# An LSTM and a GRU over 128 steps: GpSimd builds a weight table in sixteen smaller operations, and the block products begin at step 36 instead of 28

## The chip, the cores and the metric

The kernel runs on one core of a Trainium2 chip. The metric is the device time of one execution in microseconds; three runs of the kernel before gave a median of 1211.89 (1211.66 to 1212.92). Durations below are from one profiled execution.

## What is computed

Two recurrent layers run one behind the other over 32 sequences of 128 steps with 512 features; each adds its input to its output.

```python
# layer 0: LSTM, h0 = cond, c0 = 0
a = x_t @ Wx + b + prev_h @ Wh            # 4 gates of 512
i, f, o, g = sigmoid(a_i), sigmoid(a_f), sigmoid(a_o), tanh(a_g)
next_c = f * prev_c + i * g
next_h = o * tanh(next_c)
x = x + hs                                # y in the kernel
# layer 1: GRU on y, vz, vr, vh = cond @ C + b
z = sigmoid(y_t @ W_z + h @ U_z + vz)
r = sigmoid(y_t @ W_r + h @ U_r + vr)
hh = tanh(y_t @ W + (r * h) @ U + vh)
h_new = (1 - z) * h + z * hh              # g in the kernel
out = y + h_new
```

## The kernel before

The kernel is written engine by engine, each with its own list of instructions and with waits on semaphores; what stands in a list is done in that order, and no scheduler changes it. One call of `tick(t, n, i)` per engine is a step t from 0 to 128. In step t the LSTM does its step t and the GRU its step s = t - 1 (`LAG` = 1). `q = t % 4` is the step's place in its group of four steps; `r` picks one of two buffers.

Every product with weights is made of three passes over float16 parts (high x high, high x low, low x high). So each value that enters a product is split: the high part is written by ScalarE (`hi_part`, L453) or VectorE, the low part by VectorE (`lo_part`, L667). The high and low parts of the GRU state g are `g2T`, those of r·g are `rg2T`, those of h are `h2T`.

TensorE's order in a step is: W_h on h (into `ps_l`), W on y (into `ps_g`), U_z and U_r on g, then the product of Wx with x for a later step, then U on r·g. Up to step 26 the Wx product is the plain one: 48 rows of weights for each step, one step ahead. From step `FW` = 28 on, two steps are taken together and Wx and x are split in two by two blocks, so that seven block products (`seventh`, L1049) do the work of eight (the Winograd form). These need four tables T1 to T4 of differences of the blocks of Wx, which are made once, while the steps run.

That is the part around the change. In step 9 SyncE loads Wx again into `stage`. From step 12 on GpSimd makes T with subtractions (`make_t`, L378), ScalarE the high part of T (`t_high`, L499) and VectorE the low part (`t_low`, L726). A table is two slabs of 1024 columns; `quarter(area, p)` is half a slab, 512 columns. In the kernel before GpSimd makes a slab at a time, eight in all, in steps 12 to 19, and ScalarE and VectorE take quarters by the tables `T_HIGH` and `T_LOW`, which give for a step the one or two quarters that are done in it. TensorE waits for all sixteen low parts of T ahead of the first block product.

Five places of a step come back below:

- VectorE ends a step with g (L962), its transpose (L967) and, once ScalarE has the high part, the low part of g (L668 on `g2T`). Then it adds the gate sums of the next step out of PSUM (L671, `gates`), multiplies the gates (L883, `ig_fc`), adds the cell (L885), does a low part of T if there is one, adds the z and r sums (L671, `zr`), makes r·g, its transpose and its two parts (L665, L668 on `rg2T`).
- The extra work on VectorE goes by q: at q = 0 the transpose of the next four steps of x and five small scale operations, at q = 2 the low part of x and two scale operations, at q = 3 a transpose of the output and the maximum of x.
- GpSimd adds y and g for the output (`add_out`, L376) as soon as g is transposed, and y from x and h (L423) once h is there.
- ScalarE does tanh and sigmoid of the gates, tanh of the cell, the z and r sigmoid, and the high parts.
- SyncE loads x and stores the output; its list is in the order of the steps.

Of the kernel before, what the change touches and what calls it, by code (L numbers as in the profile page):

```python
# [5 lines left out]
def lstm_then_gru(nc, x, cond, wx, wh, b0, w_z, u_z, c_z, b_z, w_r, u_r, c_r, b_r, w_h, u_h, c_h, b_h, out):  # L6
# [4 lines left out]
    ALU = mybir.AluOpType  # L11
# [9 lines left out]
    LAG = 1  # L21
# [2 lines left out]
    NG = T // Q  # L24
    HI, LO = 0, 1
    PASSES = [(HI, HI), (HI, LO), (LO, HI)]
    FW = 28
    NL = 4
    SLAB = 2048
    assert T % U == 0 and J == K == 4 and U == 2 * Q and F == 2 * Q and FL == Q == NL and FW % Q == 0  # L30
# [20 lines left out]
    with ExitStack() as ctx:  # L51
# [230 lines left out]

        T_AGAIN, T_MADE = 9, 12
        QUARTERS = 4
        T_HIGH = {12: (0,), 13: (1,), 14: (2, 3), 15: (4, 5), 16: (6, 7), 18: (8, 9), 19: (10, 11), 20: (12, 13), 21: (14,), 22: (15,)}
        T_LOW = {13: (0,), 14: (1,), 15: (2,), 16: (3, 4), 17: (5, 6), 18: (7,), 19: (8,), 20: (9, 10), 21: (11, 12), 22: (13, 14), 23: (15,)}
        NG_W = FW // Q
        assert max(T_LOW) <= FW - 5

# [63 lines left out]
        def _(pool):  # L353
# [21 lines left out]
                    pool.wait_ge(o_done, group - 1)  # L375
                nc.gpsimd.tensor_tensor(oT[:, r, q, :], yT[:, q, :], gT[:, m % 2, :], ALU.add).then_inc(oT_done, 1)  # L376

            def make_t(n, k):  # L378


                to, of, less = ((t1, b12, b11), (t3, b22, b12), (t2, b22, t1), (t4, b21, t2))[n]
                if 2 * n + k >= 2:
                    pool.wait_ge(t_made, 2 * n + k - 1)
                nc.gpsimd.tensor_tensor(to[:, k, :], of[:, k, :], less[:, k, :], ALU.subtract).then_inc(t_made, 1)  # L384

            def make_s(r, group):

# [15 lines left out]
            def tick(t, n, i):  # L403
                q, r = n % Q, n // Q
                group = 2 * i + r
                if T_MADE <= t < T_MADE + 8:
                    if t == T_MADE:
                        pool.wait_ge(again_in, 16 * K)

                    pool.wait_ge(g_done, t - LAG + 1)  # L410
                    make_t((t - T_MADE) // 2, t % 2)
                if t > LAG:
                    m = (n - LAG - 1) % U
                    add_out(t - LAG - 1, m, (t - LAG - 1) // Q)
                if runs_lstm(t):
                    pool.wait_ge(hT_done, t + 1)
                    if q == 0:
                        pool.wait_ge(xT_done, group + 1)
                    if Q <= t < F + Q:

                        pool.wait_ge(zr_ps, t - Q + 1)
                        pool.wait_ge(oT_done, t - Q + 1)
                    nc.gpsimd.tensor_tensor(yT[:, q, :], xT[:, r, P * q:P * q + P], hT[:, n % 2, :], ALU.add  # L423
                                            ).then_inc(yT_done, 1)
                if F <= t < T:
                    pool.wait_ge(yT_done, t + 1)
                    pool.wait_ge(scg_done, group + 1)
                    nc.gpsimd.tensor_scalar(y_scaled[:, n % 2, :], yT[:, q, :], a_y(r), None, ALU.mult  # L428
                                            ).then_inc(y_scaled_done, 1)
                    pool.wait_ge(y_hi, t + 1 - F)  # L430
                    nc.gpsimd.tensor_tensor(y2T[:, q, LO, :], y_scaled[:, n % 2, :], y2T[:, q, HI, :], ALU.subtract  # L431
                                            ).then_inc(y_lo, 1)
                if q == Q - 1 and NG_W <= group + 2 < NG:
                    make_s(r, group + 2)

                if t == T - 1:
                    pool.wait_ge(h_done, T)
                    nc.gpsimd.tensor_tensor(y_nat[:], x_nat[:, r, P * q:P * q + P], h_nat[:], ALU.add).then_inc(y_nat_done, 1)
# [4 lines left out]
        def _(act):  # L443
# [54 lines left out]

            def t_high(p):  # L499
                n = p // QUARTERS  # L500
                act.wait_ge(t_made, 2 * n + 1 + p % QUARTERS // 2)
                if n == N_T2:

                    act.wait_ge(t_split, QUARTERS + QUARTERS // 2)
                if n == N_T4:
                    act.wait_ge(t_split, 2 * QUARTERS)
                hi_part(quarter(t_parts[n][:, HI], p), quarter(t_whole[n], p), col["a_wx"], t_hi)
# [53 lines left out]
            def tick(t, n, i):  # L561
                s, q, r = t - LAG, n % Q, n // Q
                group = 2 * i + r
                if runs_lstm(t):
# [3 lines left out]
                    nc.scalar.activation(ifo, ifo, ACT.Sigmoid).then_inc(ifo_done, 1)  # L568
                    act.wait_ge(cell_done, t + 2)
                    nc.scalar.activation(tanh_c[:], cell, ACT.Tanh).then_inc(tanh_c_done, 1)  # L570
                if t > T_MADE and t in T_HIGH:
                    t_high(T_HIGH[t][0])
                if t == T_WH:
                    after_state(t)
                if runs_gru(t):
# [13 lines left out]
                if (q == 1 and 0 < group < NG_W - 1) or t == 2:  # L589
# [2 lines left out]
                    if t >= 2 * Q:  # L592
                        act.wait_ge(gates_ps, t - 1)
                    nc.scalar.mul(x2T[:, 1 - r, HI, :], xT[:, 1 - r, :], a_x(1 - r)).then_inc(x_hi, 1)
                if t == T_MADE:
                    t_high(T_HIGH[t][0])
                elif len(T_HIGH.get(t, ())) > 1:
                    t_high(T_HIGH[t][1])
                if t != T_WH:
                    after_state(t)  # L600
                if runs_gru(t):
# [19 lines left out]
        def _(dve):  # L621
# [143 lines left out]
            def after_cell(t):  # L765
                if t == T_WU_SCALE + 2:
                    w_low(1, 1)
                if t == T_WU_SCALE + 3:
                    u_low(0, 0)
                if t == T_WU_SCALE + 4:  # L770
                    u_low(1, 1)
                    u_low(2, 0)
                if t in T_LOW:
                    t_low(T_LOW[t][-1])

            def after_keep(t):
                if t == T_WH + 1:
# [70 lines left out]
            def tick(t, n, i):  # L848
# [14 lines left out]
                    undone(gates[:, 3 * P:4 * P], ps_l[t % NL][:, 3 * P:4 * P], r_l(r), to_add[:, 3 * P:4 * P]).then_inc(tg_sum, 1)  # L863
                    undone(ifo, ps_l[t % NL][:, 0:3 * P], r_l(r), to_add[:, 0:3 * P]).then_inc(ifo_sum, 1)

                if len(T_LOW.get(t, ())) > 1:
                    t_low(T_LOW[t][0])
                if q == 0 and NG_W <= group + 1 < NG:
                    lstm_scales(1 - r, group + 1)
                if q == 1 and NG_W <= group + 1 < NG:  # L870
# [385 lines left out]
```

## Time and profile before

| what | before |
|---|---|
| median of three runs | 1211.89 us |
| the profiled execution's own time | 1213.73 us |
| span from first to last instruction | 1211.9 us |
| TensorE (PE) busy | 1174.7 us, 97% |
| VectorE (DVE) busy | 995.2 us, 82% |
| ScalarE (ACT) busy | 464.9 us, 38% |
| GpSimd (POOL) busy | 346.8 us, 29% |
| mean granted TensorE clock | 0.993 |

Busy time is the union of an engine's instructions. The chain of work that ended last lies on TensorE for 87% of the span and on VectorE for 4%. Names like `stage<-stage` are what an instruction writes and reads, "128x512" its partitions and columns.

### The profile page before, as it was taken

To read this page: it belongs to the slowest core of one execution; us is meant where nothing else is said; L and a number is where in the kernel's file an instruction comes from. 1 tells how busy PE (TensorE), PEld (TensorE's weight loads), DVE (VectorE), ACT (ScalarE), POOL (GpSimd) and SP (SyncE) were. 2 spreads that over 40 slices of the span, in tenths; PEclk is the share of its full clock that TensorE was granted. 3 is DMA by queue.
4 is the path that set the end of the run, shared out by engine and by line. 5 is a ranking of instruction groups with operands and counts; after the bars stand their busy time and mean duration, and the time that the engine had idled before them with its cause. 6 is when DMAs were issued, how large, how long until landed. Compare 5 with 4: busy or idle time off the path is not lost.

```text
span 1211.9 us, 76123 instructions
## 1 busy us (share of the span) xinstructions
PE 1174.7 (97%) x34774; PEld 868.1 (72%) x34774; DVE 995.2 (82%) x2922; ACT 464.9 (38%) x1119; POOL 346.8 (29%) x628
## 2 busy tenths in 40 slices
PE   5899999999999999999999999999999999999997
PEld 1467675566777777777777787787777778777775
DVE  2769788887888888888888888888888888888876
ACT  5565334443333333333333333333333333333332
POOL 3100244423223223232332323233232322323221
PEclk9899999999999999999999999999999999999999
DMA  9901311100111100111110011111011111101001
GB/s 312 324 11 21 142 21 21 21 8 17 22 21 21 22 12 13 22 21 22 21 22 9 17 22 22 22 21 22 6 19 22 22 22 21 21 7 19 13 13 20
DMA packets 142674, 44.21 MB, mean 36 GB/s; under 512 B 135888, under 2 KB 136144, under 8 KB 140816
## 3 DMA queue, kind: packets, MB, share of 16 engines
q1 hardware_dynamic: 140656, 38.68, 13.4%
q8 instruction: 272, 4.46, 1.5%
q0 software_dynamic: 640, 0.53, 0.2%
q14 instruction: 50, 0.41, 0.1%
q10 hardware_dynamic: 1056, 0.13, 0.1%
HBM read 30.93 MB, written 8.39 MB: 32 GB/s over the span
## 4 chain that ended last, share of the span: by engine, by line
PE 87%; DVE 4%; SPq 3%; issue 2%; DMA 1%; ACT 1%; POOL 1%; DVEq 0%; POOLq 0%
PE ps_g L986 37%; PE ps_l L986 28%; PE ps_l L1049 16%; PE ps_g L995 3%; PE ps_c L1049 3%; SPq L298 2%; DMA o_area<-in_L_cond_C_dram 1%; PE ps_l L995 1%; SPq L302 1%; DVE zr L671 0%; DVE gates L671 0%; POOL stage L384 0%; ACT zr L577 0%; DVE rgT L908 0%; DVE rg L906 0%
## 5 line engine op out<-in xcount | busy, mean ns | idle before, releaser
L986 PE MATMUL ps_l<-wh,h2T 128*32 128x512 f16 x5952 | 344.8, 379 | 0.0
L986 PE MATMUL ps_g<-w,y2T 128*32 128x384 f16 x5760 | 256.4, 326 | 1.8 <-issue 1.8
L986 PEld LDWEIGHTS ps_l<-wh,h2T 128*32 128x32 f16 x5952 | 156.1, 97 | 133.2 <-issue 1.2
L423 POOL TENSOR_TENSOR yT<-xT,hT 128x128 f32<-128x128 f32 x128 | 62.0, 485 | 566.3 <-DVE hT L841 566.3
L986 PEld LDWEIGHTS ps_g<-w,y2T 128*32 128x32 f16 x5760 | 158.8, 97 | 90.2 <-issue 2.2
L986 PE MATMUL ps_g<-u,g2T 128*32 128x256 f16 x5760 | 179.4, 273 | 0.0
L986 PEld LDWEIGHTS ps_g<-u,g2T 128*32 128x32 f16 x5760 | 155.7, 97 | 15.1
L671 DVE SCALAR_TENSOR_TENSOR zr<-ps_g,sc,term 128x256 f32<-128x256 f32 x128 | 61.8, 483 | 81.5 <-PE ps_g L986 77.8
L376 POOL TENSOR_TENSOR o_area<-yT,gT 128x128 f32<-128x128 f32 x127 | 58.8, 463 | 203.6 <-DVE gT L967 202.7
L986 PE MATMUL ps_g<-u,rg2T 128*32 128x128 f16 x5760 | 102.7, 219 | 9.6 <-DVE rg2T L665 8.8
L986 PEld LDWEIGHTS ps_g<-u,rg2T 128*32 128x32 f16 x5760 | 86.7, 96 | 20.2 <-DVE rg2T L665 14.2
L609 ACT ACTIVATE g2T<-gT,sc 128x128 f16<-128x128 f32 x120 | 48.3, 402 | 132.5 <-DVE gT L967 132.5
L577 ACT ACTIVATE zr<-zr 128x256 f32<-128x256 f32 x128 | 53.4, 417 | 112.2 <-DVE zr L671 110.8
L603 ACT ACTIVATE cand<-cand 128x128 f32<-128x128 f32 x128 | 39.7, 310 | 143.5 <-DVE cand L671 143.4
L431 POOL TENSOR_TENSOR y2T<-y_scaled,y2T 128x128 f16<-128x128 f32 x120 | 73.0, 609 | 49.6 <-ACT y2T L588 49.6
L671 DVE SCALAR_TENSOR_TENSOR gates<-ps_l,sc,stage 128x128 f32<-128x128 f32 x200 | 86.9, 476 | 0.3
L668 DVE SCALAR_TENSOR_TENSOR g2T<-gT,sc,g2T 128x128 f16<-128x128 f32 x120 | 53.5, 446 | 40.6 <-ACT g2T L609 38.0
L1049 PE MATMUL ps_l<-wx,x2T 128*32 128x256 f16 x2400 | 83.7, 273 | 0.0
L1049 PE MATMUL ps_l<-stage 128*32 128x256 f16 x2400 | 83.7, 273 | 0.0
L570 ACT ACTIVATE tanh_c<-tg_cell 128x128 f32<-128x128 f32 x128 | 39.7, 310 | 109.2 <-DVE tg_cell L885 109.2
L428 POOL TENSOR_SCALAR y_scaled<-yT,sc 128x128 f32<-128x128 f32 x120 | 77.3, 644 | 11.8
L588 ACT CAST y2T<-y_scaled 128x128 f16<-128x128 f32 x120 | 35.8, 298 | 107.1 <-POOL y_scaled L428 107.1
(128 smaller groups left out, 1855.3 us busy)
## 6 DMA issues: line engine op xcount, KB each, us to landing
x_nat<-in_x_dram SPq DMA_DIRECT2D x126, 64.0 KB, 2.6
out_dram<-o_area SPq DMA_DIRECT2D x124, 64.0 KB, 1.9
wh<-in_L_cond_Wx_dram SPq DMA_DIRECT2D x4, 1024.0 KB, 11.3
stage<-in_L_cond_Wx_dram SPq DMA_DIRECT2D x4, 1024.0 KB, 9.1
w<-in_L_cond_Wh_dram SPq DMA_DIRECT2D x3, 1024.0 KB, 19.4
u<-in_L_cond_Wh_dram SPq DMA_DIRECT2D x1, 1024.0 KB, 25.0
stage<-in_L_cond_W_z_dram SPq DMA_DIRECT2D x1, 1024.0 KB, 8.5
stage<-in_L_cond_W_r_dram SPq DMA_DIRECT2D x1, 1024.0 KB, 8.2
```

The source lines that it names most:

```text
L376: nc.gpsimd.tensor_tensor(oT[:, r, q, :], yT[:, q, :], gT[:, m % 2, :], ALU.add).then_inc(oT_done, 1)
L423: nc.gpsimd.tensor_tensor(yT[:, q, :], xT[:, r, P * q:P * q + P], hT[:, n % 2, :], ALU.add).then_inc(yT_done, 1)
L428: nc.gpsimd.tensor_scalar(y_scaled[:, n % 2, :], yT[:, q, :], a_y(r), None, ALU.mult).then_inc(y_scaled_done, 1)
L431: nc.gpsimd.tensor_tensor(y2T[:, q, LO, :], y_scaled[:, n % 2, :], y2T[:, q, HI, :], ALU.subtract).then_inc(y_lo, 1)
L570: nc.scalar.activation(tanh_c[:], cell, ACT.Tanh).then_inc(tanh_c_done, 1)
L577: nc.scalar.activation(zr[:], zr[:], ACT.Sigmoid).then_inc(zr_done, 1)
L609: nc.scalar.mul(g2T[:, HI, :], gT[:, s % 2, :], a_g(m_next // Q)).then_inc(g_hi, 1)
L668: return nc.vector.scalar_tensor_tensor(lo, value, scale, hi, ALU.mult, ALU.subtract)
L671: return nc.vector.scalar_tensor_tensor(to, ps, scale, term, ALU.mult, ALU.add)
L986: mm = nc.tensor.matmul(bank[B * j:B * j + B, c0:c1].rearrange("p (n c) -> p n c", c=B), still(a, k), moving(b, k, j), start=opens and (a, ...
L995: mm = nc.tensor.matmul(bank[rows(j), c0:c0 + weights.shape[1] // J].rearrange("p (n c) -> p n c", c=B), still[:, B * chunk:B * chunk + B] ...
L1049: mm = nc.tensor.matmul(bank[rows(j), 2 * P * half:2 * P * half + 2 * P].rearrange("p (n c) -> p n c", c=B), operand(a, k), weights(b, k). ...
```

## The change

`FW` goes from 28 to 36, so that steps 28 to 35 use the plain Wx product too. GpSimd makes T by quarters: one subtraction of 512 columns in each step from 12 to 27. Each waits for the low part of g of the step before, where it waited for g itself. ScalarE does one high part in a step, always behind tanh of the cell; VectorE one low part in a step, always behind the cell.

```diff
-    FW = 28
+    FW = 36
...
-        T_HIGH = {12: (0,), 13: (1,), 14: (2, 3), 15: (4, 5), 16: (6, 7), 18: (8, 9), 19: (10, 11), 20: (12, 13), 21: (14,), 22: (15,)}
...
+        T_HIGH = {T_MADE + 1 + p + (p >= 2 * QUARTERS): p for p in range(4 * QUARTERS)}
+        T_LOW = {t + 1: p for t, p in T_HIGH.items()}
...
-            def make_t(n, k):
-
-
-                to, of, less = ((t1, b12, b11), (t3, b22, b12), (t2, b22, t1), (t4, b21, t2))[n]
-                if 2 * n + k >= 2:
-                    pool.wait_ge(t_made, 2 * n + k - 1)
-                nc.gpsimd.tensor_tensor(to[:, k, :], of[:, k, :], less[:, k, :], ALU.subtract).then_inc(t_made, 1)
+            def make_t(p):
+
+
+                to, of, less = ((t1, b12, b11), (t3, b22, b12), (t2, b22, t1), (t4, b21, t2))[p // QUARTERS]
+                if p >= QUARTERS:
+                    pool.wait_ge(t_made, p - QUARTERS + 1)
+                nc.gpsimd.tensor_tensor(quarter(to, p), quarter(of, p), quarter(less, p), ALU.subtract).then_inc(t_made, 1)
...
-                if T_MADE <= t < T_MADE + 8:
+                if T_MADE <= t < T_MADE + 4 * QUARTERS:
...
-                    pool.wait_ge(g_done, t - LAG + 1)
-                    make_t((t - T_MADE) // 2, t % 2)
+                    pool.wait_ge(g_lo, t - F)
+                    make_t(t - T_MADE)
...
-                act.wait_ge(t_made, 2 * n + 1 + p % QUARTERS // 2)
+                act.wait_ge(t_made, p + 1)
...
+                    act.wait_ge(t_made, 2 * QUARTERS + QUARTERS // 2)
...
-                if t > T_MADE and t in T_HIGH:
-                    t_high(T_HIGH[t][0])
+                if t in T_HIGH:
+                    t_high(T_HIGH[t])
...
-                if t == T_MADE:
-                    t_high(T_HIGH[t][0])
-                elif len(T_HIGH.get(t, ())) > 1:
-                    t_high(T_HIGH[t][1])
...
-                    t_low(T_LOW[t][-1])
+                    t_low(T_LOW[t])
...
-                if len(T_LOW.get(t, ())) > 1:
-                    t_low(T_LOW[t][0])
```

GpSimd in steps 12 and 13, before. L384 is the subtraction, L376 the addition of y and g, L423 y from x and h, L428 and L431 scale y and take its low part:

```order
L384 TENSOR_TENSOR stage<-stage 128x1024
L376 TENSOR_TENSOR o_area<-yT,gT 128x128
L423 TENSOR_TENSOR yT<-xT,hT 128x128
L428 TENSOR_SCALAR y_scaled<-yT,sc 128x128
L431 TENSOR_TENSOR y2T<-y_scaled,y2T 128x128
L384 TENSOR_TENSOR stage<-stage 128x1024
```

The same place now:

```order
L384 TENSOR_TENSOR stage<-stage 128x512
L376 TENSOR_TENSOR o_area<-yT,gT 128x128
L423 TENSOR_TENSOR yT<-xT,hT 128x128
L428 TENSOR_SCALAR y_scaled<-yT,sc 128x128
L431 TENSOR_TENSOR y2T<-y_scaled,y2T 128x128
L384 TENSOR_TENSOR stage<-stage 128x512
```

The place in GpSimd's list is the same, in front of the addition of y and g; the operation has half the columns, and there are sixteen of it and no longer eight.

VectorE in step 20 (q = 0), before, from the low part of g to the z and r sums; `stage<-stage,cols` is a low part of T:

```order
L668 SCALAR_TENSOR_TENSOR g2T<-gT,sc,g2T 128x128
L671 SCALAR_TENSOR_TENSOR gates<-ps_l,sc,term 128x128
L671 SCALAR_TENSOR_TENSOR gates<-ps_l,sc,term 128x384
L668 SCALAR_TENSOR_TENSOR stage<-stage,cols 128x512
L883 TENSOR_TENSOR ig_fc<-gates,tg_cell 128x256
L885 TENSOR_TENSOR tg_cell<-ig_fc 128x128
L668 SCALAR_TENSOR_TENSOR stage<-stage,cols 128x512
L671 SCALAR_TENSOR_TENSOR zr<-ps_g,sc,term 128x256
```

The same step now, where line numbers up to the gate sums are 3 lower and behind them 5 lower:

```order
L665 SCALAR_TENSOR_TENSOR g2T<-gT,sc,g2T 128x128
L668 SCALAR_TENSOR_TENSOR gates<-ps_l,sc,term 128x128
L668 SCALAR_TENSOR_TENSOR gates<-ps_l,sc,term 128x384
L878 TENSOR_TENSOR ig_fc<-gates,tg_cell 128x256
L880 TENSOR_TENSOR tg_cell<-ig_fc 128x128
L665 SCALAR_TENSOR_TENSOR stage<-stage,cols 128x512
L668 SCALAR_TENSOR_TENSOR zr<-ps_g,sc,term 128x256
```

The low part of T between the gate sums and the gate product is gone; the one behind the cell sum has stayed.

TensorE in step 27, before, from W_h on h to the last product; L1049 is a block product:

```order
L986 MATMUL ps_l<-wh,h2T 32x512 x48
L986 MATMUL ps_g<-w,y2T 32x384 x48
L986 MATMUL ps_g<-u,g2T 32x256 x48
L1049 MATMUL ps_l<-stage 32x256 x24
L1049 MATMUL ps_l<-wx,x2T 32x256 x24
L1049 MATMUL ps_l<-wx,stage 32x256 x24
L1049 MATMUL ps_l<-stage,x2T 32x256 x12
```

The same step now:

```order
L981 MATMUL ps_l<-wh,h2T 32x512 x48
L981 MATMUL ps_g<-w,y2T 32x384 x48
L981 MATMUL ps_g<-u,g2T 32x256 x48
L981 MATMUL ps_l<-wx,x2T 32x512 x48
L981 MATMUL ps_g<-u,rg2T 32x128 x48
```

The block products of this step have given way to one plain product; they come eight steps later.

## Rows read from the trace of the kernel before

**Rows 1.** Stretches: start:end, length, each engine's busy time (instructions), PEclk, DMA, GB/s.
```profile
169.78:241.10 71.32, 65.24 (x1691) 40.91 (x1686) 61.15 (x153) 29.10 (x70) 32.00 (x36) 1.00 0.10 17
241.10:277.59 36.49, 36.49 (x974) 23.27 (x969) 31.51 (x91) 15.04 (x38) 10.43 (x21) 1.00 0.11 19
315.72:386.71 70.99, 70.99 (x2220) 54.65 (x2216) 60.84 (x184) 25.91 (x68) 21.17 (x41) 1.00 0.11 19
```

**Rows 2.** Timeline of TensorE: start, duration, the W-on-y product of steps 13, 20, 24.
```profile
169.78 2.26 PE L986 MATMUL ps_g<-w,y2T 128*32 128x384 f16 x48
...
241.10 2.12 PE L986 MATMUL ps_g<-w,y2T 128*32 128x384 f16 x48
...
277.59 2.12 PE L986 MATMUL ps_g<-w,y2T 128*32 128x384 f16 x48
```

**Rows 3.** Waits from 169.78 to 241.10: who for whom, total, times, longest.
```profile
PE ps_g L986 <- DVE rg2T L665: 6.1, 7, 1.4
```

**Rows 4.** Timeline of step 13; in brackets the idle time before it and its releaser.
```profile
170.01 2.37 POOL L384 TENSOR_TENSOR stage<-stage 128x1024 f32<-128x1024 f32 x1 [2.29 <-DVE g_nat L962]
...
170.82 1.71 DVE L668 SCALAR_TENSOR_TENSOR g2T<-gT,sc,g2T 128x128 f16<-128x128 f32 x1 [0.54 <-ACT g2T L609]
...
172.34 0.51 POOL L376 TENSOR_TENSOR o_area<-yT,gT 128x128 f32<-128x128 f32 x1
172.46 0.86 DVE L671 SCALAR_TENSOR_TENSOR gates<-ps_l,sc,term 128x128 f32<-128x128 f32 x2
...
177.22 0.85 PE L986 MATMUL ps_g<-u,rg2T 128*32 128x128 f16 x48 [1.28 <-DVE rg2T L665]
```

**Rows 5.** Single lines: ns min/median/max, first and last start, shapes.
```profile
L384 POOL TENSOR_TENSOR stage<-stage x8: 2361/2372/2383, 159.9 to 230.6; 128x1024 f32<-128x1024 f32 x8
...
L376 POOL TENSOR_TENSOR o_area<-yT,gT x127: 454/460/509, 58.2 to 1201.8; 128x128 f32<-128x128 f32 x127
...
L959 DVE TENSOR_TENSOR zc<-zr,cand x128: 281/293/578, 57.1 to 1207.7; 128x128 f32<-128x128 f32 x128
```

**Rows 6.** Timeline of steps 20 to 23, columns as in rows 4.
```profile
244.58 0.48 DVE L671 SCALAR_TENSOR_TENSOR zr<-ps_g,sc,term 128x256 f32<-128x256 f32 x1
...
250.08 0.31 DVE L967 STREAM_TRANSPOSE gT<-g_nat 128x128 f32<-128x128 f32 x1
...
250.47 0.46 POOL L376 TENSOR_TENSOR o_area<-yT,gT 128x128 f32<-128x128 f32 x1 [2.72 <-DVE gT L967]
250.93 0.35 DVE L668 SCALAR_TENSOR_TENSOR g2T<-gT,sc,g2T 128x128 f16<-128x128 f32 x1 [0.54 <-ACT g2T L609]
251.19 0.87 DVE L671 SCALAR_TENSOR_TENSOR gates<-ps_l,sc,term 128x128 f32<-128x128 f32 x2
...
252.66 0.42 DVE L883 TENSOR_TENSOR ig_fc<-gates,tg_cell 128x256 f32<-128x256 f32 x1
...
253.32 0.74 DVE L668 SCALAR_TENSOR_TENSOR stage<-stage,cols 128x512 f16<-128x512 f32 x1
...
253.65 0.71 ACT L454 ACTIVATE stage<-stage,cols 128x512 f16<-128x512 f32 x1
253.99 0.48 DVE L671 SCALAR_TENSOR_TENSOR zr<-ps_g,sc,term 128x256 f32<-128x256 f32 x1
...
255.62 0.29 DVE L665 TENSOR_SCALAR rg2T<-rgT,sc 128x128 f16<-128x128 f32 x1
...
256.08 0.84 PE L986 MATMUL ps_g<-u,rg2T 128*32 128x128 f16 x48
...
262.94 0.48 DVE L671 SCALAR_TENSOR_TENSOR zr<-ps_g,sc,term 128x256 f32<-128x256 f32 x1
...
268.87 0.35 DVE L668 SCALAR_TENSOR_TENSOR g2T<-gT,sc,g2T 128x128 f16<-128x128 f32 x1 [0.47 <-ACT g2T L609]
```

**Rows 7.** Timeline of step 23: a VectorE product beside GpSimd's sums of x blocks.
```profile
275.84 0.45 POOL L397 TENSOR_TENSOR stage<-xT 128x128 f32<-128x128 f32 x1
275.96 0.48 DVE L959 TENSOR_TENSOR zc<-zr,cand 128x128 f32<-128x128 f32 x1 [0.38 <-ACT cand L603]
```

More of the change, by code:

```diff
@@ L284, in lstm_then_gru @@
         QUARTERS = 4
-        T_HIGH = {12: (0,), 13: (1,), 14: (2, 3), 15: (4, 5), 16: (6, 7), 18: (8, 9), 19: (10, 11), 20: (12, 13), 21: (14,), 22: (15,)}
-        T_LOW = {13: (0,), 14: (1,), 15: (2,), 16: (3, 4), 17: (5, 6), 18: (7,), 19: (8,), 20: (9, 10), 21: (11, 12), 22: (13, 14), 23: (15,)}
+        T_HIGH = {T_MADE + 1 + p + (p >= 2 * QUARTERS): p for p in range(4 * QUARTERS)}
+        T_LOW = {t + 1: p for t, p in T_HIGH.items()}
         NG_W = FW // Q
```

## The prediction

> **What bounds the kernel now.** I first cut the span into stretches by step and read each engine's busy time there, then the waits of the slow stretch, then the order of work inside one slow and one undisturbed step. TensorE works through a step in a fixed order: W_h of the LSTM on h, W of the GRU on y, U on g, then the next step's W_x on x, then U on r·g. The start of the W-on-y product marks the step: step 13 starts at 169.78, step 20 at 241.10, step 24 at 277.59 [rows 2]. Steps 20 to 23 take 36.49 us with TensorE busy all of it: 9.12 a step, bound by TensorE. Steps 13 to 19 take 71.32 us with TensorE busy 65.24. Steps 28 to 35, on block products, take 70.99, 8.87 a step, again all TensorE [rows 1]. The granted clock is 1.00 in all three, so the clock plays no part.
>
> So seven steps lose 71.32 - 7 x 9.12 = 7.46 us. The reader is to see in the waits of that stretch that TensorE waits seven times for the high part of r·g, up to 1.4 us [rows 3]. Step 13 shows why: GpSimd starts its 1024-column subtraction at 170.01 and keeps it up for 2.37 us; VectorE's low part of g starts at 170.82 and is held until it ends, 1.71 us where step 21 has 0.35; the gate sums come at 172.46, all that follows is late, and the U product on r·g has waited 1.28 us when it starts [rows 4, 6].
>
> **The change part by part.**
>
> Eight operations of 2.37 us go [rows 5]. The first (step 12) costs nothing measurable, the other seven cost the 7.46 us: **-7.46**.
>
> Sixteen operations of 512 columns come. No row has that shape; the nearest are 0.46 us for 128 columns and 2.37 for 1024 [rows 5]. Half of the large one is 1.19, four of the small ones 1.84. A line through both gives 0.46 + 384/896 x 1.91 = 1.28 us; I take it, since the small and the large one are the same operation on the same engine and differ in columns alone. Each waits for the low part of g, so that part is 0.35 us again. GpSimd follows VectorE after 0.08 us (transpose over at 250.39, addition at 250.47) [rows 6].
>
> What runs beside it? Behind the low part VectorE does the two gate sums, which read PSUM. In step 13 GpSimd's addition of y and g lies on them from 172.46 to 172.85 and they take 0.86 us as against 0.87 in step 21 [rows 4, 6]: no delay. The next VectorE operation with two SBUF inputs is the gate product at L883. In step 21 the low part ends at 251.28, so the new operation would end at 251.28 + 0.08 + 1.28 = 252.64; the gate product starts at 252.66 [rows 6]. The cover fits to 0.02 us. But behind the subtraction stands GpSimd's addition of y and g (L376), which until now was over before the low part of g; it is 0.46 us long and now falls on the gate product or the cell sum. Its delay D lies between 0 (the product gets in first and the addition fits into a gap), 0.19 (L959, held by a GpSimd operation that had started before it: 0.48 against its median 0.29 [rows 5, 7]) and 0.46 (the whole addition). I take 0.35, nearer the whole, as the addition stands ready and the product arrives just behind the subtraction.
>
> The shared port is what rows 4 and 7 show held; the Trainium skill, page "SBUF — State Buffer", section "Who interferes with whom", says that whichever of the two starts first has the port for its whole instruction, and that a VectorE operation with at most one SBUF input does not contend outside the two-port modes. By that rule D is 0.46 wherever the product comes second, and the sum below would end at -3.3 instead of -4.2; the gate sums' row agrees with its second half.
>
> What does D cost? Behind the product come the cell sum, the low part of T (one now, from 253.32 to 254.06), then the z and r sums at 253.99, 1.33 behind the start of the product; the high part of r·g ends at 255.91 and TensorE takes it up at 256.08 [rows 6]. From this 0.17 I count 0.05 as usable, as loading the weights must come first. By the step's place in its group of four:
> - In steps with t mod 4 = 2 the low part of g ends early and the z and r sums wait for TensorE anyway: nothing.
> - t mod 4 = 3: the step before has the scales and the low part of x; its z and r sums start at 262.94 and the low part of g ends at 269.22, 6.28 later. t mod 4 = 0 lies behind the maximum of x. In both, D moves the z and r sums by 0.1 to 0.2, inside TensorE's cover, but hands that on to the next low part of g.
> - t mod 4 = 1 is the tight one (step 21 above): the step before holds the transpose of x and five scale operations, 6.70 us from z and r sums (244.58) to the end of the low part of g (251.28) [rows 6]. Here D = 0.35 and 0.12 handed on give 0.47, less 0.05: 0.42 us.
>
> Such steps with a subtraction and a low part of T are 17, 21 and 25 (step 13 has no low part yet): 3 x 0.42 = **+1.3**. With D = 0.46 the handed-on part is about 0.3 and the sum 2.2; with D = 0.19 it is about 0.5.
>
> Block products from step 36: steps 28 to 35 become plain ones, 8 x 9.12 - 70.99 = **+1.99** [rows 1]. The changeover only moves by eight steps.
>
> The high part of T on ScalarE now always stands between tanh of the cell and the z and r sigmoid: 253.65 to 254.36, while the z and r sums end at 254.47 [rows 6], so it is hidden; it starts with the cell and moves with it, so it stays hidden when D comes. One low part less before the gate product in some steps was hidden behind ScalarE's sigmoid. The added wait for the low part of g holds GpSimd's queue: behind it stand the addition of y and g (read by the output's transpose two steps later) and the y addition, which waits for h some 4 us later. SyncE's loads and stores are not moved. The last low part of T comes with step 30, TensorE asks for it in step 33.
>
> Sum: -7.46 + 1.3 + 1.99 = **-4.2 us**. The profiled execution took 1213.73 (span 1211.9), so 1209.5 by its count; the median of the three runs, 1211.89, lies 1.84 below it, so I predict 1211.89 - 4.2 = **1207.7**.
>
> **The rivals.**
> 1. The cover just holds: the product gets the port first and the addition of y and g finds a gap. Nothing is lost: -7.46 + 1.99 = -5.5, 1206.4. For it: 252.64 against 252.66. Against: the addition has no other place to go.
> 2. The new operation is longer than the line, 1.5 to 1.6 us, inside the bounds of 1.19 and 1.84. Then it ends 0.25 or more behind the start of the product, and steps with t mod 4 = 3 and 0 lose too, together some 0.3 us on each of the 15 steps from 13 to 27: +4.5, net -1.0, 1210.9. For it: no row has 512 columns. Against it: two halves would then take 0.6 to 0.8 us more than the whole of 2.37, and a whole operation of 128 columns, with all that is fixed in it, takes only 0.46.
> 3. Slower: the gate sums, which read their bias from SBUF, are held by the 512-column operation as the low part of g is held now. They would then start 1.36 us behind the low part of g, against a hold of 1.36 in step 13 (1.71 - 0.35): each step loses about what one loses now, 7.46 / 7 = 1.07, over 15 steps 16.0; net 16.0 - 7.46 + 1.99 = +10.5, 1222.4. It decides from 0.36 us a step upward (5.5 / 15). Against it: the gate sums of step 13 beside a GpSimd addition at 0.86.
> 4. It doesn't do what it says: T is not ready at step 33 and TensorE stands. Three steps, 27 us, lie between; only a GpSimd queue held by something unseen could use them up.
>
> **How the numbers follow.** Forecast 0.59 (its own range 1206.9 to 1208.6, from D between 0.19 and 0.46), rival 1 0.20, rival 2 0.15, rival 3 0.05, rival 4 0.01. About 0.2% (2.4 us) is what a measurement of this kernel can tell from no change: below 1209.5 is faster, above 1214.3 slower. Forecast and rival 1 are faster, and so is a quarter of rival 2: 0.83; the rest of it 0.11; slower 0.06. The range is 1206.0 (rival 1 and some tenths for stray steps) to 1210.6, which leaves out the slower half of rival 2 and rivals 3 and 4.
>
> **What would show each step.** The GpSimd subtractions x16 near 1.28 us, each starting 0.1 behind the low part of g; that low part at 0.35 throughout. Steps 13 to 27 at 9.12 save for 17, 21 and 25 with about 0.4 more, where TensorE waits for the high part of r·g. The gate product or the cell sum lengthened by 0.2 to 0.5 beside the addition of y and g. Steps 28 to 32 at 9.12, and 36 onward at about 8.87. Gate sums above 0.9 us, or a subtraction above 1.4, would make the prediction wrong.

## The result and the profile after

Six runs of the changed kernel had a median of 1206.4 us (1205.25 to 1207.78), six of the kernel before 1211.78. The ratio is 0.9951 with a 95% interval of 0.9941 to 0.9962: 5.9 us faster, between 4.6 and 7.2. Applied to the 1211.89 of the kernel before that is 1205.95, a few hundredths under the low end of the range, 1206.0; the forecast was 1207.7. The ratio is not the quotient of the two medians, which lie 5.4 us apart; by these the time would be 1206.5, just inside the range. Faster came true, the size did not.

| what | after |
|---|---|
| median of six runs | 1206.4 us |
| the profiled execution's own time, its span | 1206.86 us, 1205.1 us |
| TensorE, VectorE, ScalarE, GpSimd busy | 98%, 81%, 38%, 29% |
| mean granted TensorE clock | 0.994 |

Two lines of the page of the changed kernel: busy time, share and instructions of each engine, and the shares of the chain that ended last.

```profile
PE 1176.5 (98%) x34486; PEld 859.5 (71%) x34486; DVE 980.0 (81%) x2904; ACT 463.8 (38%) x1117; POOL 343.6 (29%) x628
...
PE 94%; SPq 3%; DMA 1%; DVE 1%; issue 0%; ACT 0%; DVEq 0%
```

TensorE now makes up 94% of the chain (87% before) and VectorE 1% (4% before). Next, stretches of the changed kernel, with the columns of [rows 1]: steps 13 to 19, 20 to 23, 28 to 35, and 12 to 35 together, each from the start of a W-on-y product to that of another.

```profile
168.63:232.85 64.22, 64.22 (x1690) 41.45 (x1685) 51.78 (x150) 26.57 (x66) 23.77 (x35) 1.00 0.12 20
232.85:269.46 36.61, 36.61 (x968) 23.16 (x964) 29.06 (x87) 14.35 (x36) 13.55 (x20) 1.00 0.10 18
306.08:380.70 74.62, 74.62 (x2044) 49.05 (x2040) 58.03 (x174) 26.30 (x68) 20.27 (x40) 1.00 0.10 18
159.49:380.70 221.21, 221.21 (x5901) 144.40 (x5897) 175.45 (x519) 84.86 (x214) 74.77 (x120) 1.00 0.10 18
```

Steps 13 to 19 took 71.32 [rows 1] and take 64.22 now: 0.38 more than seven steps of 9.12, so 7.08 of the 7.46 are back. Steps 20 to 23 take 0.12 more than before. Steps 28 to 35 take 74.62, 3.63 more than before, as the two long steps of the changeover to block products (9.44 and 10.75 us) are steps 33 and 34 now and were 25 and 26 before; what the later start costs by itself is measured below. The granted clock is 1.00 in each of these stretches, as it was.

The same split of the kernel before: up to the start of step 9, steps 12 to 35, and from step 36 to the end.

```profile
0.00:131.19 131.19, 110.38 (x2387) 68.38 (x2390) 86.94 (x212) 72.53 (x95) 22.74 (x42) 0.95 0.49 156
160.65:386.71 226.06, 219.98 (x6189) 152.61 (x6185) 190.15 (x537) 85.89 (x216) 77.38 (x120) 1.00 0.10 18
386.71:1211.93 825.22, 816.64 (x25488) 625.93 (x25480) 697.76 (x2111) 296.56 (x782) 239.36 (x455) 1.00 0.10 18
```

Steps 12 to 35 went from 226.06 to 221.21 us: the change gives **4.85 us** there, where the sum forecast 4.17. What the runs show beyond that is looked at in the first experiment.

The new operation and its place in the kernel: the subtraction alone (ns min/median/max, first and last start), then who waits for whom in steps 12 to 35 (total, times, longest), and the same wait of the weight loads (PEld) in steps 13 to 19 of the kernel before.

```profile
L384 POOL TENSOR_TENSOR stage<-stage x16: 1277/1285/1297, 159.9 to 297.7; 128x512 f32<-128x512 f32 x16
```

```profile
PEld ps_g L981 <- DVE rg2T L662: 2.0, 5, 0.5
```

```profile
PEld ps_g L986 <- DVE rg2T L665: 9.3, 7, 1.9
```

The sixteen subtractions take 1285 ns each, forecast 1.28 us. The wait for the high part of r·g at TensorE's weight loads, 9.3 us in seven waits before, is now 2.0 us; the matmuls, which waited 6.1 us [rows 3], no longer show one. The wait is longer than what a step loses by it: step 17 below shows 0.47 us on its rows and is 0.15 us longer than a plain step. So losses are taken from the lengths of the steps, here and below, and not from the waits, nor from TensorE's busy time, which fills all of these stretches.

Step 17 of the changed kernel, one of the three tight steps; the timeline has start, duration, engine, line, operation, and in brackets the idle time before it and its releaser. W on y starts at 205.36.

```profile
206.06 0.35 DVE L665 SCALAR_TENSOR_TENSOR g2T<-gT,sc,g2T 128x128 f16<-128x128 f32 x1 [0.54 <-ACT g2T L606]
206.33 0.87 DVE L668 SCALAR_TENSOR_TENSOR gates<-ps_l,sc,term 128x128 f32<-128x128 f32 x2
206.49 1.29 POOL L384 TENSOR_TENSOR stage<-stage 128x512 f32<-128x512 f32 x1 [3.62 <-DVE g2T L665]
...
207.31 1.48 PE L981 MATMUL ps_g<-u,g2T 128*32 128x256 f16 x48
207.74 0.46 POOL L376 TENSOR_TENSOR o_area<-yT,gT 128x128 f32<-128x128 f32 x1
207.79 0.69 DVE L878 TENSOR_TENSOR ig_fc<-gates,tg_cell 128x256 f32<-128x256 f32 x1 [0.59 <-ACT gates L569]
...
209.38 0.48 DVE L668 SCALAR_TENSOR_TENSOR zr<-ps_g,sc,term 128x256 f32<-128x256 f32 x1
...
211.02 0.29 DVE L662 TENSOR_SCALAR rg2T<-rgT,sc 128x128 f16<-128x128 f32 x1
...
211.36 0.68 PEld L981 LDWEIGHTS ps_g<-u,rg2T 128*32 128x32 f16 x48 [0.47 <-DVE rg2T L662]
```

The low part of g is 0.35 us again, the gate sums take 0.87 beside the subtraction, and the addition of y and g (L376) gets in 0.05 us ahead of the gate product (L878), which takes 0.69 instead of 0.42 [rows 6]. The product ends 0.28 behind the addition. That is the collision that was forecast, in its place, but D is 0.27 and not 0.35, and the step is 9.26 us instead of 9.11: it loses 0.15, where 0.42 was forecast. The high part of r·g is ready at 211.31 (211.02 + 0.29) and its weight load starts 0.05 behind it.

### The profile page after: what moved, and what is told of

The parts are those of the page before. It is cut to its first block, busy times and chain, and to the rows that moved or that the text cites. A ratio compares the mean times of both kernels' runs of the same rounds, so it can differ in the third digit from the quotient of the medians.

```text
span 1205.1 us, 75517 instructions
## 1 busy us (share of the span) xinstructions
PE 1176.5 (98%) x34486; PEld 859.5 (71%) x34486; DVE 980.0 (81%) x2904; ACT 463.8 (38%) x1117; POOL 343.6 (29%) x628
## 4 chain that ended last, share of the span: by engine, by line
PE 94%; SPq 3%; DMA 1%; DVE 1%; issue 0%; ACT 0%; DVEq 0%
PE ps_g L981 39%; PE ps_l L981 34%; PE ps_l L1044 15%; PE ps_g L990 3%; PE ps_c L1044 2%; SPq L298 2%; DMA o_area<-in_L_cond_C_dram 1%; PE ps_l L990 1%; SPq L302 1%; DVE zr L668 0%; SPq L309 0%; ACT zr L578 0%; DVE rg L901 0%; SPq L307 0%; DVE rgT L903 0%
## 5 line engine op out<-in xcount | busy, mean ns | idle before, releaser
L423 POOL TENSOR_TENSOR yT<-xT,hT 128x128 f32<-128x128 f32 x128 | 61.8, 483 | 541.8 <-DVE hT L838 541.8
L376 POOL TENSOR_TENSOR o_area<-yT,gT 128x128 f32<-128x128 f32 x127 | 58.1, 458 | 192.3 <-DVE gT L962 191.4
L578 ACT ACTIVATE zr<-zr 128x256 f32<-128x256 f32 x128 | 53.3, 417 | 110.7 <-DVE zr L668 109.7
L981 PE MATMUL ps_l<-wx,x2T 128*32 128x512 f16 x1604 | 93.2, 379 | 0.0
L431 POOL TENSOR_TENSOR y2T<-y_scaled,y2T 128x128 f16<-128x128 f32 x120 | 73.3, 611 | 49.6 <-ACT y2T L589 49.6
L428 POOL TENSOR_SCALAR y_scaled<-yT,sc 128x128 f32<-128x128 f32 x120 | 77.0, 642 | 11.8
L668 DVE SCALAR_TENSOR_TENSOR gates<-ps_l,sc,stage 128x128 f32<-128x128 f32 (+1 forms) x184 | 80.0, 477 | 0.2
L1044 PE MATMUL ps_l<-wx,x2T 128*32 128x256 f16 x2208 | 76.8, 273 | 0.0
L1044 PE MATMUL ps_l<-stage 128*32 128x256 f16 x2208 | 76.8, 273 | 0.0
```

The lines of the kernel that those rows point to most:

```text
L578: nc.scalar.activation(zr[:], zr[:], ACT.Sigmoid).then_inc(zr_done, 1)
L668: return nc.vector.scalar_tensor_tensor(to, ps, scale, term, ALU.mult, ALU.add)
L981: mm = nc.tensor.matmul(bank[B * j:B * j + B, c0:c1].rearrange("p (n c) -> p n c", c=B), still(a, k), moving(b, k, j), start=opens and (a, ...
L1044: mm = nc.tensor.matmul(bank[rows(j), 2 * P * half:2 * P * half + 2 * P].rearrange("p (n c) -> p n c", c=B), operand(a, k), weights(b, k). ...
```

## Experiments

The theory: the long subtraction held the low part of g, and what is left is the collision of the addition of y and g with the gate product. The rivals: the collision costs nothing, or something else makes steps 13, 17, 21 and 25 longer. All gains below are against runs of the kernel before on the same chip.

**The same kernel again.** To see how far one comparison carries, the changed kernel ran again beside the experiments, without an edit.

> The changed kernel once more, beside the three below. Theory (the steps tell it): seven slow steps gone (-7.46), eight plain steps more (+1.99), 0.72 lost in steps 13, 17, 21 and 25, so about 4.8 less than before in steps 12 to 35, and 221.2 us again from the start of step 12 to that of step 36; what the first comparison showed beyond 4.8 lies outside these steps and differs from run to run, so the ratio here falls between 0.9945 and 0.9965. Rival: something outside the steps of the change got faster for good, by 0.6 to 1.9 us; then the stretches before step 9 and after step 36 are shorter again by as much and the ratio stays at 0.995 or below.

It had a median of 1207.32, ratio 0.9965 (0.9953 to 0.9978), 4.2 us faster. Of the same kernel, once more on another chip:

> The changed kernel beside the two below on one chip. From the stretches: 4.85 us below before, ratio 0.9960. Rival: the first comparison was right with 0.9951, 5.9 below.

1206.55, ratio 0.9958 (0.9946 to 0.9971), 5.1 us faster. So three comparisons give 5.9, 4.2 and 5.1, around the 4.85 of the trace. In the three traces of the changed kernel steps 12 to 35 take 221.21, 221.25 and 221.23. The kernel before was also traced again, without an edit:

> The kernel before once more, for its trace. Theory: steps 12 to 35 take 226.1 us again, as fixed by the order of work; the stretch ahead of step 9 (131.2 in the first trace, 129.1 to 130.7 in the others) and that behind step 36 (813.2 to the start of step 128, 812.1 to 812.7 in the others) differ from one execution to the next, and this trace of before falls among the others. Rival: before is slower there by its own doing, 131 and 813 again.

It took 1211.02 in one run. Its stretches, split as for the kernel before above:

```profile
0.00:129.73 129.73, 110.81 (x2386) 68.98 (x2390) 87.00 (x212) 72.55 (x95) 22.76 (x42) 0.95 0.48 157
159.20:385.31 226.11, 220.00 (x6190) 153.08 (x6186) 190.20 (x537) 85.90 (x217) 77.39 (x120) 1.00 0.10 18
385.31:1209.21 823.90, 815.90 (x25488) 625.29 (x25480) 697.67 (x2111) 296.54 (x782) 239.44 (x455) 1.00 0.10 18
```

Steps 12 to 35 agree to 0.05 us. The start of step 9 comes 1.46 earlier, and the part from step 36 on is 1.32 shorter, without any change in the code. The three traces of the changed kernel lie between these two at both ends (130.04, 130.61 and 130.70 up to step 9; 824.35, 824.10 and 824.79 from step 36 on), so no trace shows anything outside the changed steps that got faster for good. So the steps 12 to 35 can be compared to a tenth of a us in one trace each, while the parts outside, which the change doesn't touch, differ by over a us from one execution to the next.

**Block products alone.** The kernel before with one edit:

```diff
-    FW = 28
+    FW = 36
```

> The kernel before with the block products from step 36, T made as before in eight operations of 1024 columns. Theory: eight plain steps of 9.12 in place of block steps, +1.99: 1213.8, ratio 1.0016. Rival (block products save nothing or a plain step costs more than 9.12 there): no change, or +3 and more.

1212.85, ratio 1.0013 (1.0004 to 1.0021). Steps 12 to 35 of it:

```profile
158.51:386.57 228.06, 221.92 (x5902) 144.94 (x5897) 182.48 (x519) 85.04 (x215) 73.27 (x112) 1.00 0.10 17
```

228.06 against 226.06: 2.00 us slower, forecast 1.99. The third term of the sum holds.

**The addition of y and g ahead of the subtraction.** GpSimd's list in the changed kernel, the collision taken away:

```diff
+                if t > LAG:
+                    m = (n - LAG - 1) % U
+                    add_out(t - LAG - 1, m, (t - LAG - 1) // Q)
                 if T_MADE <= t < T_MADE + 4 * QUARTERS:
...
                     make_t(t - T_MADE)
-                if t > LAG:
-                    m = (n - LAG - 1) % U
-                    add_out(t - LAG - 1, m, (t - LAG - 1) // Q)
```

> The changed kernel with GpSimd's addition of y and g ahead of the subtraction and no longer behind it; all else as changed. Theory (the addition behind the subtraction holds the gate product for 0.26): the product is back at 0.42 in all of steps 12 to 27, steps 17, 21 and 25 at 9.11 where they took 9.26, step 13 at about 9.2 where it took 9.38; 0.5 to 0.7 us less than the changed kernel. Rival A (the subtraction itself reaches into the product, since the two ends differ by 0.02 us): the product stays above 0.5 in steps with t mod 4 = 1, and 0.3 or less is gained. Rival B (the product would be held whatever comes first, as the addition goes later): no change.

1206.26, ratio 0.9957 (0.9943 to 0.9970); again, on another chip:

> The addition first, again. From the stretches: 0.7 below the changed kernel, 5.55 below before, ratio 0.9954. Rival: no difference from the changed kernel, as two kernels whose runs spread by 2 us.

1205.96, ratio 0.9949 (0.9935 to 0.9963). Steps 12 to 35 and step 17 of the first of these; W on y starts at 204.97.

```profile
159.38:379.88 220.50, 220.50 (x5901) 196.46 (x5897) 172.19 (x519) 84.99 (x214) 74.91 (x120) 1.00 0.10 18
```

```profile
205.32 0.46 POOL L376 TENSOR_TENSOR o_area<-yT,gT 128x128 f32<-128x128 f32 x1 [2.72 <-DVE gT L962]
205.78 0.35 DVE L665 SCALAR_TENSOR_TENSOR g2T<-gT,sc,g2T 128x128 f16<-128x128 f32 x1 [0.54 <-ACT g2T L606]
...
206.21 1.28 POOL L384 TENSOR_TENSOR stage<-stage 128x512 f32<-128x512 f32 x1 [0.43 <-DVE g2T L665]
...
207.51 0.43 DVE L878 TENSOR_TENSOR ig_fc<-gates,tg_cell 128x256 f32<-128x256 f32 x1 [0.59 <-ACT gates L569]
...
208.27 0.27 PE L981 MATMUL ps_g<-u,g2T 128*32 128x256 f16 x1
...
208.84 0.48 DVE L668 SCALAR_TENSOR_TENSOR zr<-ps_g,sc,term 128x256 f32<-128x256 f32 x1
```

The addition is over before the low part of g starts, the gate product takes 0.43, and steps 13, 17, 21 and 25 are all at 9.11 or 9.12. For step 13 about 9.2 had been expected. The stretch is 220.50, and 220.51 in the other run: the collision cost 221.21 - 220.50 = **0.71 us**, all of the surplus of the four steps. The theory holds and the rivals fall; in step 13 something is added to the collision, which is looked at below. The runs' times alone could not have shown it: their intervals overlap with those of the changed kernel.

The rows also show the cover that the forecast had wrong. Here the z and r sums start 3.87 us behind W on y (208.84), 0.11 later than in step 21 of the kernel before (253.99, with W on y at 250.23), and the step loses nothing. In step 17 of the changed kernel they start 4.02 behind (209.38), and it loses 0.15. So 0.11 to 0.12 us are usable, not 0.05. The high part of r·g fits this: it was ready 0.17 before TensorE took it up in step 21 of the kernel before, and 0.05 before the weight load in step 17 of the changed kernel. So 0.05 can't be used and 0.12 can; the prediction had it the other way round.

**Waiting for g and no longer for its low part.** The changed kernel with the wait of the kernel before, which separates the halving from the new wait:

```diff
-                    pool.wait_ge(g_lo, t - F)
+                    pool.wait_ge(g_done, t - LAG + 1)
```

> The changed kernel with the wait of before: the subtraction of 512 columns waits for g and not for the low part of g. Theory (port): it starts 0.08 behind g and holds the low part of g until 1.36 behind it, about 0.4 us, in every step of 12 to 27; the gate product is not held, as the addition of y and g then lies beside the gate sums. In steps with t mod 4 = 1 the delays of three steps add up and TensorE waits about 0.5; in all 1.5 to 2.5 lost where the changed kernel loses 0.7: 1207.3 to 1208.3. Rival (the wait is what brought the gain, the halves nothing): every step from 13 to 27 loses near what it lost before, 0.5 to 1.07, and the time is 1211 or more.

1206.58, ratio 0.9961 (0.9949 to 0.9974). Steps 12 to 35 and step 17, where W on y starts at 205.23:

```profile
159.36:380.60 221.24, 221.24 (x5902) 146.03 (x5897) 176.62 (x519) 84.84 (x215) 74.76 (x120) 1.00 0.10 18
```

```profile
205.13 1.28 POOL L384 TENSOR_TENSOR stage<-stage 128x512 f32<-128x512 f32 x1 [2.38 <-DVE g_nat L957]
...
205.94 0.62 DVE L665 SCALAR_TENSOR_TENSOR g2T<-gT,sc,g2T 128x128 f16<-128x128 f32 x1 [0.54 <-ACT g2T L606]
206.37 0.51 POOL L376 TENSOR_TENSOR o_area<-yT,gT 128x128 f32<-128x128 f32 x1
...
207.94 0.42 DVE L878 TENSOR_TENSOR ig_fc<-gates,tg_cell 128x256 f32<-128x256 f32 x1 [0.59 <-ACT gates L569]
...
209.27 0.48 DVE L668 SCALAR_TENSOR_TENSOR zr<-ps_g,sc,term 128x256 f32<-128x256 f32 x1
```

The expectation missed: the stretch is 221.24, the same as with the new wait. The subtraction now starts ahead of the low part of g and holds it, 0.62 us instead of 0.35, as much as the gate product lost before; the addition falls on the gate sums, the product is 0.42 again, and the z and r sums start 4.04 behind W on y, as with the new wait. A delay of 0.27 us costs the same at either place. So the new wait brought nothing beside the halving. With the halving go the spreading over sixteen steps and at most one low part of T in a step, which were not run by themselves. That they are not the cause is argued from the kernel before: its steps 13, 14 and 15 have one low part of T each and lose 1.6, 0.4 and 1.3 us, while its steps 20, 21 and 22 have two and no subtraction, and are at 9.11 to 9.13.

**The new wait alone.** The kernel before, still with 1024 columns and `FW` = 28:

```diff
-                    pool.wait_ge(g_done, t - LAG + 1)
+                    pool.wait_ge(g_lo, t - F)
```

> The kernel before with one line changed: the subtraction of 1024 columns waits for the low part of g and no longer for g; block products from step 28, T in eight operations. Theory (port, the length decides): the low part of g is back at 0.35, but the subtraction lasts until 2.45 behind it and holds the gate product, or ahead of it a low part of T, for about a microsecond; steps 13 and 15 lose 0.8, 16 about 1.3, 17 about 2, 14 and 18 nothing, 19 about 0.8: 5 to 6 us lost where before lost 7.5, time 1209.5 to 1210.5. Rival (the wait alone frees the chain, as the sums behind the low part of g hide what GpSimd does): the seven steps come to 9.12 to 9.3 and the time to 1204.5 to 1205.5. Second rival (the held work is only moved): as before, 1211.9.

1210.75, ratio 0.9993 (0.9984 to 1.0002), no difference that can be told. Steps 12 to 35 take 224.95, so 1.1 less than before; steps 13 to 19 still lose 6.3 where they lost 7.46, a little more than was expected. Step 17:

```profile
209.14 2.37 POOL L384 TENSOR_TENSOR stage<-stage 128x1024 f32<-128x1024 f32 x1 [3.60 <-DVE g2T L668]
...
209.77 2.30 DVE L668 SCALAR_TENSOR_TENSOR stage<-stage,cols 128x512 f16<-128x512 f32 x1
...
211.47 0.91 POOL L376 TENSOR_TENSOR o_area<-yT,gT 128x128 f32<-128x128 f32 x1
...
215.55 0.85 PE L986 MATMUL ps_g<-u,rg2T 128*32 128x128 f16 x48 [1.89 <-DVE rg2T L665]
```

The low part of g is free, but the long subtraction now holds VectorE's next operation with two SBUF inputs, a low part of T, for 2.30 us where it takes 0.74 by itself [rows 6], and TensorE waits 1.89 us. And the addition of y and g takes 0.91 us instead of 0.46: it starts while the low part of T still runs, and ends 0.31 behind it. Here the VectorE operation that the first GpSimd operation held gets its turn ahead of the second.

**High parts of T one step later.** In the changed kernel step 13 is at 9.38, though it has no low part of T. Its rows:

```profile
172.30 0.48 DVE L668 SCALAR_TENSOR_TENSOR zr<-ps_g,sc,term 128x256 f32<-128x256 f32 x1
172.43 0.71 ACT L454 ACTIVATE stage<-stage,cols 128x512 f16<-128x512 f32 x1
...
173.04 0.40 ACT L578 ACTIVATE zr<-zr 128x256 f32<-128x256 f32 x1
...
173.41 0.46 POOL L423 TENSOR_TENSOR yT<-xT,hT 128x128 f32<-128x128 f32 x1 [1.85 <-DVE hT L838]
173.47 0.54 DVE L901 TENSOR_TENSOR rg<-zr,g_nat 128x128 f32<-128x128 f32 x1
```

The z and r sums end at 172.78 (172.30 + 0.48), but ScalarE started a high part of T of 0.71 us at 172.43, so the sigmoid (L578) comes only at 173.04; it ends when GpSimd has just begun the y addition (L423), and r·g (L901) takes 0.54 instead of 0.29. To test it, step 13 loses its high part:

```diff
-        T_HIGH = {T_MADE + 1 + p + (p >= 2 * QUARTERS): p for p in range(4 * QUARTERS)}
+        T_HIGH = {T_MADE + 2 + p: p for p in range(4 * QUARTERS)}
```

> The changed kernel with the first eight high and low parts of T one step later (from step 14 and 15), so that step 13 has no high part. Theory (step 13 loses 0.27, more than steps 17, 21 and 25 with 0.15, because its high part of T ends behind the z and r sums and holds ScalarE's sigmoid of them, as there is no low part of T yet that would make those sums late as well): step 13 takes 9.11 to 9.15 where it took 9.38, the gate product in it still lengthened to 0.68, steps 17, 21 and 25 unchanged at 9.26. Rival (step 13 loses by the lengthened product like the others, and by more as the low part of g comes 0.1 later in it): step 13 stays at 9.3 or above.

One run, 1207.28, with no interval. Step 13 of it:

```profile
172.62 0.27 PE L981 MATMUL ps_g<-u,g2T 128*32 128x256 f16 x1
...
173.52 0.42 ACT L578 ACTIVATE zr<-zr 128x256 f32<-128x256 f32 x1 [0.30 <-DVE zr L668]
...
173.97 0.29 DVE L901 TENSOR_TENSOR rg<-zr,g_nat 128x128 f32<-128x128 f32 x1
```

Here ScalarE had been idle for 0.30 us ahead of the sigmoid, r·g is 0.29, and the step is at 9.11, though the gate product is still at 0.68: the high part of T is needed for the loss. So is the collision. In the kernel with the addition first step 13 (W on y at 168.51) has its high part of T and is at 9.11 all the same:

```profile
172.06 0.71 ACT L454 ACTIVATE stage<-stage,cols 128x512 f16<-128x512 f32 x1
172.71 0.42 ACT L578 ACTIVATE zr<-zr 128x256 f32<-128x256 f32 x1
```

The high part starts 3.55 behind W on y here and 3.80 behind it (168.63) in the changed kernel, while the z and r sums start 3.67 to 3.68 behind it in both. So in step 13 the held gate product moves the cell and with it the high part of T, but not the z and r sums, and the sigmoid has to wait.

But step 17 of this run became 9.38 instead of 9.26, which was not expected, and the stretch is 221.05, 0.16 better than the changed kernel and not 0.27. Its rows, with W on y at 205.79:

```profile
206.60 0.35 DVE L665 SCALAR_TENSOR_TENSOR g2T<-gT,sc,g2T 128x128 f16<-128x128 f32 x1 [0.54 <-ACT g2T L606]
...
209.92 0.48 DVE L668 SCALAR_TENSOR_TENSOR zr<-ps_g,sc,term 128x256 f32<-128x256 f32 x1
```

The low part of g starts 0.81 behind W on y, as it does with the addition first (205.78, against 204.97), where the changed kernel has 0.70 (206.06, against 205.36). So all of VectorE's work lies 0.11 later in the step, the z and r sums start at 4.13 instead of 4.02, and the loss grows by about as much, from 0.15 to 0.27. TensorE's U product on g also ends later in such steps: 3.57 behind W on y in the step 13 just shown (172.62 + 0.27, against 169.32) and in step 17 with the addition first (208.27 + 0.27, against 204.97), where it ends at 3.43 in step 17 of the changed kernel (207.31 + 1.48, against 205.36). These are steps that no stall has gone before; the changed kernel has its first stall in step 13. That the stall is what shifts the later steps was not tested by itself.

**A better version?** With the addition first, GpSimd has room for two subtractions in steps with t mod 4 = 2. Steps 14, 18 and 22 take two, T is done three steps sooner, and the block products begin with step 32:

```diff
-    FW = 36
+    FW = 32
...
-        T_HIGH = {T_MADE + 1 + p + (p >= 2 * QUARTERS): p for p in range(4 * QUARTERS)}
-        T_LOW = {t + 1: p for t, p in T_HIGH.items()}
+        T_MAKE = {t: (t - T_MADE + sum(t > d for d in (14, 18, 22)), ) for t in range(T_MADE, T_MADE + 13)}
+        for d in (14, 18, 22):
+            T_MAKE[d] += (T_MAKE[d][0] + 1,)
+        T_HIGH = {**{13 + p: (p,) for p in range(10)}, 23: (10, 11), 24: (12, 13), 25: (14,), 26: (15,)}
+        T_LOW = {**{14 + p: (p,) for p in range(11)}, 25: (11, 12), 26: (13, 14), 27: (15,)}
...
-                    make_t(t - T_MADE)
+                    for p in T_MAKE[t]:
+                        make_t(p)
```

> On top of the kernel with the addition first: T in 13 steps, with two subtractions in each of steps 14, 18 and 22, high and low parts packed to step 27, block products from step 32. Theory: four plain steps become block steps, -1.0 to -1.1. In the three steps with two subtractions these end at 2.65 behind the low part of g, hold the gate product until then, and the z and r sums come at 4.1 behind the start of the W-on-y product, where the trace shows 0.15 lost at 4.02: 0.25 each, 0.7 in all; net -0.3 on the kernel with the addition first, 220.2 us from step 12 to step 36 as against 220.5. Rival (the delay is handed on to the next two steps, which lose too): 0.5 or more slower than that kernel. Rival (hidden wholly): -1.1.

1206.4, ratio 0.9957 (0.9943 to 0.9970). Again, beside the kernel with the addition first and the changed kernel, on one chip:

> The addition first, T in 13 steps and block products from step 32, again. From the stretches: 1.5 below the changed kernel and 6.35 below before, ratio 0.9948, the fastest of the four. Rival: no faster than the kernel with the addition first, as the medians of the first call had it (1206.4 and 1206.3).

1205.56, ratio 0.9950 (0.9937 to 0.9962), where the addition first had 1205.96 and the changed kernel 1206.55. Steps 12 to 35 of the first of the two runs (219.92 us in the second), and its step 18, with W on y at 215.07:

```profile
160.18:379.88 219.70, 219.70 (x6046) 150.59 (x6041) 177.83 (x528) 85.31 (x216) 76.87 (x124) 1.00 0.10 18
```

```profile
215.29 2.52 POOL L388 TENSOR_TENSOR stage<-stage 128x512 f32<-128x512 f32 x2 [0.36 <-DVE g2T L672]
...
216.76 1.33 DVE L887 TENSOR_TENSOR ig_fc<-gates,tg_cell 128x256 f32<-128x256 f32 x1 [0.59 <-ACT gates L574]
...
219.00 0.48 DVE L675 SCALAR_TENSOR_TENSOR zr<-ps_g,sc,term 128x256 f32<-128x256 f32 x1
```

The two subtractions show as one row of 2.52 us. The second has started 0.2 before the gate product and holds it to its own end, 1.33 us, but the z and r sums start at 3.93, and the step loses 0.08. Steps 14, 18 and 22 lost 0.18, 0.08 and 0.07, where 0.25 each had been expected, and the stretch is 0.5 shorter than the 220.2 expected. By its steps this is the fastest, 219.70 and 219.92 against 220.50 and 221.21; the intervals of the times overlap, so by the time it is not shown to be faster than the changed kernel, nor than the one with the addition first.

## Why the prediction was right in part

- **The seven slow steps, -7.46: right.** The low part of g is 0.35 us throughout and steps 14, 15, 16, 18 and 19 are at 9.11 to 9.13. With the wait alone 6.3 of the loss stay; with the halving and the wait of before the stretch is as short as with both.
- **The new operation at 1.28 us: right**, 1285 ns in the middle, starting 0.08 us behind the low part of g. Rival 2 falls. The Trainium skill, "GPSIMD Engine Reference", section "3.1 Elementwise — side-by-side cycle accounting", gives about 2.6 cycles for an element. The two shapes here differ by 1087 ns in 512 columns (2372 [rows 5] less 1285), 2.12 ns a column; at the 1.2 GHz that the same page gives for the engine that is an estimated 2.55 cycles: the trace agrees.
- **The gate sums not held: right**, 0.87 us beside the subtraction. Rival 3 falls.
- **The collision, +1.3: the step that failed.** The mechanism and its place were right, and 0.71 was measured. Of its working, D was 0.27 instead of 0.35, inside its bounds of 0.19 and 0.46. Nothing was handed on: the low part of g in steps 17, 21 and 25 ends 1.05 behind W on y, just as in step 21 of the kernel before, so the 0.12 for it falls away. And 0.12 of TensorE's cover was usable instead of 0.05. 0.27 - 0.12 = 0.15 us in each of three steps: 0.45 for them and not 1.3.
- **Step 13, missed.** It was counted at nothing because it has no low part of T. The sentence that failed is that the high part of T moves with the cell and so stays hidden: with no low part of T between, the z and r sums do not move with the cell, and the high part reaches past them. That costs 0.27 us. 0.45 + 0.27 = 0.72, the 0.71 of the experiment.
- **Block products later, +1.99: right**, 2.00. T was ready, rival 4 falls.
- **The sum.** -7.46 + 0.71 + 2.00 = -4.75, and the trace has -4.85; plain steps of 9.11 to 9.14 where 9.12 was counted can make up the last tenth. Neither the forecast (-4.2) nor rival 1 (-5.5), but halfway. Rival 1's reason was false: the product did not get in first, though the whole loss was small.
- **The range.** With 0.71 in place of 1.3 the sum gives 1207.1, inside the range; the mis-sized collision alone does not carry the time out of it. The range ended some tenths below rival 1. That left too little room on the low side for what a comparison adds of its own: the interval of the ratio is 1.3 us to either side, the three comparisons of the same kernel lie 1.7 apart, and 5.9 is the largest of them. That such a spread sits outside the changed steps is shown by the two traces of the kernel before; how much of the 1.1 us between 5.9 and 4.85 is spread can't be told.

The rule weighed in the prediction, the Trainium skill, "SBUF — State Buffer", section "Who interferes with whom", agrees with the runs in who is held: the first to start holds the other, and the gate sums, with one SBUF input, are not held. By it D was put at 0.46 and the sum at -3.3; the measured 0.27 is less (0.46 - 0.05 - 0.14), since the gate product started 0.05 behind the addition and ended only 0.28 behind its end, instead of its whole 0.42.

## What to carry to other kernels

A long operation on one engine that holds a short one on another is best cut to a size at which what it holds has cover. In this kernel its length was worth several us, and whether it started ahead of or behind the low part of g 0.03. Ask of every operation that moves which instruction it now overlaps, and count all that changes in a step, also where something is missing from it. In a tuned kernel, read gains of a few us from the lengths of steps, which repeat to a tenth, and give the range of the time the spread of a comparison on top.

## What the runs showed that was not expected

- A VectorE operation held by GpSimd isn't delayed by what is left of the GpSimd operation and then its own full length: the gate product of 0.42 us ended 0.28 behind the GpSimd operation in step 17 (0.69 in all), and likewise behind the second of two subtractions (1.33 us, ending 0.28 behind). The rows of the kernel before already had it: the held low part of g of step 13 ended 0.15 behind the subtraction where it takes 0.35 by itself [rows 4, 6], and L959 0.15 behind the addition where it takes 0.29 [rows 5, 7]. The whole addition of 0.46 less these 0.14 to 0.20 is an estimated D of 0.26 to 0.32, close to the 0.27 that came.
- In step 17 with the wait alone the held VectorE operation got its turn between two GpSimd operations back to back, and the second of these was stretched: 0.91 instead of 0.46 us.
- The U product on g can end 0.14 us later in one step than in another of the same length (3.57 against 3.43 behind W on y, steps of 9.11), together with VectorE's work 0.11 later in the step. It costs nothing until something else makes the step tight.
